# Softmax sums by products with ones on TensorE, in place of ScalarE's accumulators, in an eight-core stack of attention layers

## The chip, the cores and the metric

The kernel runs on all 8 cores of one Trainium2 chip. Two cores share one of the four sequences of the batch; both compute the first three layers of it whole, and the last layer for their own 128 of its 256 rows. No core waits for another. The metric is the device time in microseconds (us) of the slowest core. A core has five engines with queues of their own: TensorE (PE in the profile; its weight loads are PEld), VectorE (DVE), ScalarE (ACT), GpSimd (POOL) and SyncE (SP), which starts the transfers. They wait for one another by semaphores.

## The reference

Four layers follow one another on x (4 x 256 x 128). Each has one or two attentions of 16 heads (8 in layer 2), with masks or added biases, and norms and small products around them; layer 2 ends in a recurrence over the 256 rows.

```python
score = softmax(energy / sqrt(dk))          # over the 256 keys of a row, for each head
out = einsum('bhst,bhtk->bhsk', score, V)
x1 = layernorm(x + out, g, b)
x2 = layernorm(x1 + attention(x1, context), g, b)
...
s = silu(s @ A.T) + u_t                     # layer 2, for each of 256 rows
```

What matters here is the softmax's division: out is the sum over the keys of exp(score - max) times V, divided by the sum over the keys of exp(score - max).

## The kernel before, in words

A tile is 128 rows of the sequence, and a job is one attention on one tile. There are twelve: L0S, L0C, L1C, L1S and L2A, each on tiles 0 and 1 (phase 1), then, after the recurrence, L3S and L3C on the core's own tile (phase 3). A job runs over groups of four heads: four groups with 16 heads, two with 8, so 44 groups in all. The job of L0S on tile 0 sees only 128 keys; the others 256.

A group goes through five stations, which the functions below show. `core_scores` (PE) writes the scores of its four heads to two PSUM banks. `core_max` (DVE) takes the row maxima, two heads at a time; with a bias it also adds it and writes the sum to SBUF. `core_exp` (ACT, L1124) takes one exponential of 128x256 for each head, and lets ACT's accumulator give the row's sum: that is a second instruction, ACTIVATION_READ_ACCUMULATOR. `core_turn` (PE, L860) transposes the exponentials, and `core_keep` (ACT L1137, DVE L1247) copies them to SBUF. `core_values` (PE, L880) multiplies them with V: the array's 128 columns are used as four tiles of 32, one for each head of the group, and eight products of 32x128 (two chunks of 128 keys for four heads) add to one PSUM tile, `mixed`, which is features x rows.

The sums come out as rows x heads, but are wanted as features x rows. So once a job's last exponentials are done, three steps put them there: `invert` (DVE: L1439 takes the reciprocal of 128x16, L1440 spreads it to 128x128), `spread` (PE: L904 transposes it, and ACT copies it to `inverse_rows`, L1159), and `normalize` (DVE, L1445) multiplies `mixed` by it into `ZT`. `normalize` opens the chain of small steps that ends the layer on that tile (output projection, norm, next projections).

The order of work is fixed at build time. `Plan` walks the groups and places the small steps of the two tiles between the stations, by two strings of digits (`FILLS1`, `EARLY1`; `FILLS3`, `EARLY3`) and by a model of the engines' clocks (`Clock`), which picks the PSUM bank of each small step and says how many filler products (`keep_warm`, L790: 128x512 on zeros, never read) stand ahead of a step on which PE is expected to wait. Every engine then issues its own part of that one order, strictly in turn. `beside_core` puts `invert` ahead of the transposes of a job's last group, and `spread` behind them. The first product of a job into `mixed` waits until the job before has been normalized:

```python
before = plan.done[f"normalize {plan.jobs[n - 1][0].name}", plan.lanes[n - 1]]
steps_done({before.lane: before.k})
```

Of the kernel before, what the change touches and what calls it, by code (L numbers as in the profile page):

```python
# [20 lines left out]
P = 128  # L21
B = 4
CORES = 8
S = 256
# [138 lines left out]
def background(s):  # L163
# [23 lines left out]

ON_PE = {"spread", "l0_ln1", "l0_ln2", "project", "lengths", "mask_keys", "turn", "l0_fc1", "l0_fc2", "out_projection", "out_side",
         "ff1", "ff2", "l2_in", "l2_u", "mod", "mod_out", "target"}
ON_ACT = {"spread", "turn", "l0_fc1", "ff1", "l2_in", "mod"}  # L190

# [20 lines left out]
class Step:  # L212


    def __init__(self, name, lane, job, counts, bank, before):
# [28 lines left out]
        if self.norms:  # L244
# [5 lines left out]

PE_STEP = {"spread": 0.12, "l0_ln1": 0.12, "l0_ln2": 0.12, "project": 0.25, "lengths": 0.45, "turn": 0.12, "l0_fc1": 0.25, "l0_fc2": 0.25, "out_projection": 0.25,
           "out_side": 0.25, "ff1": 0.45, "ff2": 0.9, "l2_in": 0.25, "l2_u": 0.25, "mod": 0.45, "mod_out": 0.25, "target": 0.25,
           "mask_keys": 0.25}
ACT_STEP = {"spread": 0.3, "turn": 0.3, "l0_fc1": 0.35, "ff1": 0.7, "l2_in": 0.35, "mod": 0.3}
DVE_STEP = {"project": 0.35, "lengths": 1.1, "invert": 0.3, "normalize": 0.3, "l0_ln1": 0.9, "l0_ln2": 0.9, "l0_fc2": 0.9,
            "out_projection": 0.9, "out_side": 0.3, "l1_ln2": 0.9, "ff2": 1.2, "l2_ln_x": 0.6, "l2_ln_base": 0.6,
# [16 lines left out]
class Clock:  # L273
# [41 lines left out]
    def step(self, st, others):  # L315
        bank = st.bank
        before = self.lane_before[st.lane] if st.after < st.k - 1 else self.lane[st.lane]
        self.lane_before[st.lane] = self.lane[st.lane]
        w, t = st.what, max(before, others) + SIGNAL
        wide = st.operand  # L320
        if st.on_pe:
            t = self.on_pe(max(t, self.bank[bank] + SIGNAL), 0.86 if wide else PE_STEP[w]) + DRAIN
        if w == "normalize":
            t = max(t, self.pe + DRAIN)
        if w == "invert":
            t = max(t, self.act)
        if w in ON_ACT:
            self.act = t = max(self.act, t) + ACT_STEP[w]
        elif wide:
            if st.upper:  # L330
                self.act = t = max(self.act, t) + 0.55
                self.dve = t = max(self.dve, t + SIGNAL) + 0.65
            else:
                start = max(self.dve, t)
                self.bank[bank] = start + 0.65
                self.dve = t = start + 1.8
        else:
            start = max(self.dve, t)
            if st.on_pe and st.early:
                self.bank[bank] = start + 0.3  # L340
            self.dve = t = start + DVE_STEP[w] + 0.25 * st.norms
        if st.on_pe and not st.early:
            self.bank[bank] = t
        if st.norms:
            t += POOL_NORM - 0.25
        self.lane[st.lane] = t
        return t


class Plan:  # L350
# [5 lines left out]
    def __init__(self, jobs, first, behind, fills, early):  # L356
# [19 lines left out]
        while at < len(self.groups):  # L376
# [4 lines left out]
            if ahead == at + 1 and ahead < len(self.groups) and next(self.early) == "1":  # L381
                self.scores(ahead)
                ahead += 1
            last = m == jobs[n][0].groups - 1
            if last:
                self.beside_core("invert", n)
            self.part("turn", at)
            self.held.discard(at)
            if last:
                self.beside_core("spread", n)  # L390
            self.fill()
# [23 lines left out]
    def beside_core(self, what, n):  # L415

        a, s = self.jobs[n]
        queue = [[], []]
        queue[s] = [(f"{what} {a.name}", n)]
        self.pop(s, queue)  # L420

# [115 lines left out]
def build(nc, t):  # L537

    ctx = ExitStack()
    with ctx:  # L540
# [83 lines left out]
        probs_t = [sb(f"probs_t{i}", [P, 4 * S]) for i in range(2)]  # L624
        sums = [sb(f"sums{i}", [P, 16]) for i in range(TILES)]
        inverse_rows = sb("inverse_rows", [P, S])
        inverse = [sb(f"inverse{i}", [P, P]) for i in range(TILES)]
# [70 lines left out]
        def tile_values(a, s):  # L698
            n = SPREAD * a.heads + SPREAD - a.width
            return values[a][:, s * n:(s + 1) * n]  # L700

        def head_values(a, s):

            return tile_values(a, s)[:, SPREAD - a.width:].rearrange("p (h d) -> p h d", h=a.heads)[:, :, 0:a.width]
# [46 lines left out]

        CONSTS_MADE = 10

        @block.gpsimd
        def _(pool):
            pool.memset(filler[:, :], 0.0).then_inc(consts_made, 1)  # L756
            pool.memset(ones[:, :], 1.0).then_inc(consts_made, 1)
            pool.memset(q_row0[:, :, :], 0.0).then_inc(consts_made, 1)

# [32 lines left out]
        def tensor_phase(pe, ph, plan, sig, need):  # L792
# [71 lines left out]
            def core_values(n, m):  # L864
# [9 lines left out]
                for c in range(chunks):  # L874
                    for pos in range(4):
                        if c == 0 and pos % 2 == 0:
# [6 lines left out]
                                         start=(m == 0 and c == 0), stop=(m == a.groups - 1 and c == chunks - 1),  # L883
                                         skip_group_check=True)
                last.then_inc(sig["mixed_ready"], 1)

            def lane_step(st):
# [12 lines left out]

                if a is not None and w not in ("lengths", "spread"):
                    need("l0_rest" if a is L0C else a.layer)
                if w == "spread":
                    last = pe.transpose(out[:, 0:P], inverse[s][:, :], ident[:, :])  # L904
                elif w in ("l0_ln1", "l0_ln2"):
                    last = pe.transpose(out[:, 0:P], tile(feat["ZT"], s), ident[:, :])
# [199 lines left out]
        def scalar_phase(act, ph, plan, sig, need):  # L1106
            last_group = plan.jobs[-1], plan.jobs[-1][0].groups - 1

            def core_exp(n, m):
# [6 lines left out]
                for pos in range(4):  # L1116
# [5 lines left out]
                    else:  # L1122
                        src = probs[gi % 2][:, pos, :]
                    last = act.activation(probs[gi % 2][:, pos, 0:seen], src, ACT.Exp,  # L1124
                                          bias=minus_max[:, gi % 2, pos:pos + 1], scale=-1.0 if a.added else 1.0,
                                          accum_out=sums[s][:, head(a, m, pos):head(a, m, pos) + 1])
                    if pos % 2 == 1:
# [12 lines left out]
            def lane_step(st):  # L1140
# [16 lines left out]
                act.wait_ge(sig[f"product_ready{st.lane}"], st.product)  # L1157
                if w == "spread":
                    last = act.activation(tile(inverse_rows, s), src[:, 0:P], ACT.Copy)  # L1159
                elif w == "turn":  # L1160
                    last = act.activation(tile(feat[st.args[1]], s), src[:, 0:P], ACT.Copy)  # L1161
# [46 lines left out]
        def vector_phase(dve, ph, plan, sig, need, link, done):  # L1208
# [127 lines left out]
            for at, (kind, n, m) in enumerate(plan.order):  # L1336
# [93 lines left out]
                elif w == "mask_keys":  # L1430
# [215 lines left out]
```

## Time and profile before

| | |
|---|---|
| median of 3 runs | 287.71 us (286.92 to 288.34) |
| the profiled execution | 287.16 us; span of its slowest core 285.3 us (cores 277.6 to 285.3) |
| PE busy | 238.9 us, 84% of the span |
| DVE busy | 177.3 us, 62% |
| ACT busy | 152.6 us, 53% |
| POOL busy | 20.8 us, 7% |
| chain that ended last | PE 41%, DVE 29%, ACT 18%, issue 7% |

The profile is of the slowest core. PE's busy time contains the filler products (L790, 57.9 us into `turned`), so its 84% is not all work that is needed. The chain is the row of instructions that ended last, followed back from the end: the time of an instruction that is not on it is covered by something else. A TensorE product of float32 appears as two records, so eight products of `core_values` are a piece of x16.

### The profile page before, as it was taken

How to read it: one execution, taken by the hardware profiler on the slowest of the kernel's cores; microseconds unless marked ns; L12 is line 12 of the kernel's file. 1: busy time of each engine (PE TensorE's matmuls, PEld its weight loads, DVE VectorE, ACT ScalarE, POOL GpSimd, SP SyncE). 2: the span in 40 equal slices, each digit the busy share in tenths (PEclk: the TensorE clock that was granted, in tenths of full speed). 3: DMA queues.
4: the chain of work that ended last, by engine and by line, in shares of the span. 5: the costliest groups of instructions: out<-in, count | busy, mean ns of one | idle time of the engine just before them, and what ended most of it. 6: DMA issues, size and time to landing. Idle time of an engine off the chain costs nothing.

```text
span 285.3 us, 5733 instructions; the slowest of 8 cores (277.6 to 285.3 us)
## 1 busy us (share of the span) xinstructions
PE 238.9 (84%) x2020; PEld 157.4 (55%) x2020; DVE 177.3 (62%) x616; ACT 152.6 (53%) x527; POOL 20.8 (7%) x60
## 2 busy tenths in 40 slices
PE   5988869898879878788898888977879996997993
PEld 2556548555646645646565454653649755653542
DVE  1365968878889688786666827667350276646632
ACT  2226646315667458458788861364427838526731
POOL 7000010011101101100000204110110000010011
PEclk9999977999999999995999999999598998899999
DMA  6999995000000000700000000000000000000000
GB/s 124 174 326 282 347 334 204 2 0 0 3 0 3 2 0 0 291 7 2 1 2 1 2 0 1 2 1 2 1 0 2 0 2 0 3 0 1 2 0 17
DMA packets 3921, 15.32 MB, mean 54 GB/s; under 512 B 944, under 2 KB 2608, under 8 KB 2992
## 3 DMA queue, kind: packets, MB, share of 16 engines
q1 hardware_dynamic: 3888, 14.90, 17.4%
q8 instruction: 18, 0.29, 0.4%
q14 instruction: 15, 0.12, 0.1%
HBM read 14.83 MB, written 0.07 MB: 52 GB/s over the span
## 4 chain that ended last, share of the span: by engine, by line
PE 41%; DVE 29%; ACT 18%; issue 7%; DMA 2%; POOL 1%; SPq 0%; POOLq 0%; DVEq 0%; ACTq 0%
ACT probs L1124 12%; PE turned L860 8%; PE chain_ps L899 7%; PE scores L899 6%; PE mixed L880 5%; DVE probs L1226 4%; DVE minus_max_raw L1231 3%; PE turned L790 3%; PE scores L842 3%; ACT probs_t L1137 2%; DVE whole L1307 2%; ACT upper L1152 2%; DVE stacked_q L1314 2%; PE scores L1018 2%; PE turned L1020 2%
## 5 line engine op out<-in xcount | busy, mean ns | idle before, releaser
L1124 ACT ACTIVATE probs<-probs,minus_max 128x256 f32<-128x256 f32 x96 | 47.7, 497 | 22.1 <-DVE minus_max L1226 17.4
L790 PE MATMUL turned<-filler 128*128 128x512 bf16 x218 | 57.9, 392 | 1.3 <-POOL filler L756 1.3
L860 PE MATMUL turned<-ident,probs 128*128 128x128 f32 x336 | 51.1, 294 | 6.6 <-ACT probs L1124 6.6
L1124 ACT ACTIVATE probs<-scores,minus_max 128x256 f32<-128x256 f32 (+1 forms) x80 | 35.2, 461 | 31.8 <-DVE minus_max L1235 22.5
L860 PEld LDWEIGHTS turned<-ident,probs 128*128 128x128 f32 x336 | 38.7, 148 | 18.5 <-ACT probs L1124 12.9
L1137 ACT ACTIVATE probs_t<-turned 128x512 f32<-128x512 f32 (+1 forms) x60 | 33.2, 577 | 10.8 <-PE turned L860 10.6
L790 PEld LDWEIGHTS turned<-filler 128*128 128x128 bf16 x218 | 20.2, 101 | 21.2 <-issue 4.5
L1226 DVE CUSTOM_DVE_ANT_0 probs<-scores,bias 128x256 f32<-128x256 f32 x64 | 23.7, 419 | 9.3 <-PE scores L842 9.2
L1247 DVE COPY probs_t<-turned 128x512 f32<-128x512 f32 (+1 forms) x28 | 18.2, 650 | 15.6 <-PE turned L860 15.3
L779 POOL TENSOR_TENSOR variance<-moments,eps 128x1 f32<-128x1 f32 x21 | 4.1, 194 | 259.2 <-DVE moments L1262 259.2
L1231 DVE TENSOR_REDUCE minus_max_raw<-scores 128x2 f32<-128x512 f32 (+1 forms) x32 | 19.8, 618 | 3.6 <-PE scores L842 3.6
L880 PE MATMUL mixed<-probs_t,x_values 128*32 128x128 f32 x288 | 16.0, 289 | 6.7 <-ACT probs_t L1137 4.9
L1124 ACT ACTIVATION_READ_ACCUMULATOR probs<-probs,minus_max 128x1 f32 x96 | 18.0, 187 | 0.0
L1124 ACT ACTIVATION_READ_ACCUMULATOR probs<-scores,minus_max 128x1 f32 x80 | 17.2, 214 | 0.0
L880 PEld LDWEIGHTS mixed<-probs_t,x_values 128*32 128x32 f32 x288 | 8.2, 112 | 13.0 <-ACT probs_t L1137 7.9
L1226 DVE CUSTOM_DVE_ANT_0 probs<-scores,added 128x256 f32<-128x256 f32 x32 | 11.5, 420 | 2.0 <-PE scores L842 2.0
L783 POOL TENSOR_TENSOR rstd<-variance,minus_half 128x1 f32<-128x1 f32 x21 | 11.7, 555 | 1.6
L1020 PE MATMUL turned<-filler 128*64 128x224 bf16 x42 | 11.3, 281 | 0.0
L1152 ACT ACTIVATE upper<-chain_ps 128x512 fp32r<-128x512 f32 x9 | 5.4, 599 | 10.2 <-PE chain_ps L899 10.1
L880 PE MATMUL mixed<-probs_t,values_l0c 128*32 128x128 f32 x192 | 8.9, 279 | 2.2 <-ACT probs_t L1137 1.8
L1161 ACT ACTIVATE XT<-chain_ps 128x128 f32<-128x128 f32 x9 | 2.5, 279 | 14.5 <-PE chain_ps L909 14.5
L1018 PE MATMUL scores<-h_over_u,w 128*64 128x86 f32 (+1 forms) x56 | 8.7, 256 | 1.7 <-DVE h_over_u L1506 1.7
(259 smaller groups left out, 388.3 us busy)
## 6 DMA issues: line engine op xcount, KB each, us to landing
bias<-in_bias SPq DMA_DIRECT2D x4, 2048.0 KB, 25.6
w_l<-in_w_l SPq DMA_DIRECT2D x2, 1024.0 KB, 15.2
rows<-in_rows SPq DMA_DIRECT2D x1, 1728.0 KB, 15.9
rows<-in_rows SPq DMA_DIRECT2D x1, 448.0 KB, 7.1
w_l<-in_w_l SPq DMA_DIRECT2D x1, 384.0 KB, 16.3
w_l<-in_w_l SPq DMA_DIRECT2D x1, 320.0 KB, 4.8
w_l<-in_w_l SPq DMA_DIRECT2D x1, 192.0 KB, 4.4
w<-in_w SPq DMA_DIRECT2D x1, 192.0 KB, 17.1
```

The costliest lines, as they stand in the source:

```text
L783: pool.tensor_tensor(rstd[st.lane][:, :], variance[st.lane][:, :], minus_half[:, :], ALU.pow)\
L790: pe.matmul(out, filler[:, 0:P], filler[:, :], start=True, stop=True)
L860: last = pe.transpose(turned[:, half, q * S + c * P:q * S + (c + 1) * P], probs[gi % 2][:, 2 * half + q, c * P:(c + 1) * P], ident[:, :])
L880: last = pe.matmul(mixed[SPREAD * pos:SPREAD * (pos + 1), 0:P], tile_values(a, c)[:, at:at + SPREAD], probs_t[gi % 2][:, pos * S + c * P:p ...
L899: return pe.matmul(out[:, at:at + width], lhs, rhs, start=start, stop=stop)
L1018: pe.matmul(z_bank[s][:, 0:end - first], w64[:, 0:NS], h_over_u[i % 2][:, first:end], start=True, stop=True)\
L1020: pe.matmul(turned[0:NS, 0, 0:SCAN_FILLER], filler[:, 0:NS], filler[:, 0:SCAN_FILLER], start=True, stop=True)
L1124: last = act.activation(probs[gi % 2][:, pos, 0:seen], src, ACT.Exp, bias=minus_max[:, gi % 2, pos:pos + 1], scale=-1.0 if a.added else 1. ...
L1137: act.activation(kept_part(probs_t[gi % 2][:, part * 512:(part + 1) * 512], a, s), kept_part(turned[:, part, :], a, s), ACT.Copy).then_inc ...
L1226: last = dve.tensor_tensor_reduce(probs[par][:, pos, :], src[:, pos, :], added_l3[a] if a.bias is None else pair_bias[a.bias, s][:, m, pos ...
L1231: last = dve.tensor_reduce(out[:, par, half], src[:, half, :], axis=AX.X, op=ALU.max, negate=True)
L1247: dve.tensor_copy(kept_part(probs_t[gi % 2][:, 512:1024], a, s), kept_part(turned[:, 1, :], a, s))\
```

## The change

The exponentials no longer use the accumulator. In its place `core_values` issues, behind the group's eight products with V, eight more of the same shape, whose weights are a window of zeros and ones (`ones_windows`, made by POOL at the start), into columns 128 to 255 of `mixed`: there every feature's row gets the sum of its own head. `normalize` then takes the reciprocal of that 128x128 block and multiplies. `invert`, `spread` and `beside_core` go. `Clock` gets 1.2 in place of 0.3 for `normalize`.

```diff
-DVE_STEP = {"project": 0.35, "lengths": 1.1, "invert": 0.3, "normalize": 0.3, ...
+DVE_STEP = {"project": 0.35, "lengths": 1.1, "normalize": 1.2, ...
...
-            last = m == jobs[n][0].groups - 1
-            if last:
-                self.beside_core("invert", n)
             self.part("turn", at)
             self.held.discard(at)
-            if last:
-                self.beside_core("spread", n)
             self.fill()
...
+        def ones_window(a, m):
+            window = ones_windows[a.width]
+            return window[:, SPREAD - a.width * (m + 1):2 * SPREAD - a.width * (m + 1)]
...
-        CONSTS_MADE = 10
+        CONSTS_MADE = 16
...
+            for w, window in ones_windows.items():
+                pool.memset(window[:, 0:SPREAD - w], 0.0).then_inc(consts_made, 1)
+                pool.memset(window[:, SPREAD - w:SPREAD], 1.0).then_inc(consts_made, 1)
+                pool.memset(window[:, SPREAD:], 0.0).then_inc(consts_made, 1)
...
+                for c in range(chunks):
+                    for pos in range(4):
+                        last = pe.matmul(mixed[SPREAD * pos:SPREAD * (pos + 1), P:2 * P], ones_window(a, m),
+                                         probs_t[gi % 2][:, pos * S + c * P:pos * S + (c + 1) * P],
+                                         start=False, stop=(m == a.groups - 1 and c == chunks - 1),
+                                         skip_group_check=True)
                 last.then_inc(sig["mixed_ready"], 1)
...
-                if w == "spread":
-                    last = pe.transpose(out[:, 0:P], inverse[s][:, :], ident[:, :])
...
                     last = act.activation(probs[gi % 2][:, pos, 0:seen], src, ACT.Exp,
-                                          bias=minus_max[:, gi % 2, pos:pos + 1], scale=-1.0 if a.added else 1.0,
-                                          accum_out=sums[s][:, head(a, m, pos):head(a, m, pos) + 1])
+                                          bias=minus_max[:, gi % 2, pos:pos + 1], scale=-1.0 if a.added else 1.0)
...
-                if w == "spread":
-                    last = act.activation(tile(inverse_rows, s), src[:, 0:P], ACT.Copy)
...
-                elif w == "invert":
-
-                    dve.wait_ge(sig["probs_ready"], 2 * plan.base[st.job + 1])
-                    link(dve.reciprocal(sums[s][:, 0:a.heads], sums[s][:, 0:a.heads]))
-                    last = dve.tensor_copy(inverse[s][:, :].rearrange("p (h d) -> p h d", h=a.heads),
-                                           sums[s][:, 0:a.heads].unsqueeze(2).to_broadcast([P, a.heads, a.width]))
                 elif w == "normalize":
 
                     dve.wait_ge(sig["mixed_ready"], plan.base[st.job + 1])
-                    last = dve.tensor_tensor(tile(feat["ZT"], s), mixed[:, 0:P], tile(inverse_rows, s), ALU.mult)
+                    link(dve.reciprocal(inverse[s][:, :], mixed[:, P:2 * P]))
+                    last = dve.tensor_tensor(tile(feat["ZT"], s), mixed[:, 0:P], inverse[s][:, :], ALU.mult)
```

The plan moves with it. On PE, at the end of the job L1C on tile 0, the rows were (`mixed` is the product with V, `turned` the transposes, `wide_k_l1s` the keys' projection of L1S):

```order
L880 MATMUL mixed<-probs_t,values_l1c 32x128 x8
L860 MATMUL turned<-ident,probs 128x128 x8
L904 MATMUL chain_ps<-ident,inverse 128x128
L899 MATMUL scores<-XT,wide_k_l1s 128x128 x4
L880 MATMUL mixed<-probs_t,values_l1c 32x128 x8
L899 MATMUL chain_ps<-w_l,CMT 128x128
```

and are now

```order
L874 MATMUL mixed<-probs_t,values_l1c 32x128 x8
L881 MATMUL mixed<-probs_t,ones_windows 32x128 x8
L854 MATMUL turned<-ident,probs 128x128 x8
L899 MATMUL chain_ps<-XT,wide_k_l1s 128x128 x4
L874 MATMUL mixed<-probs_t,values_l1c 32x128 x8
L881 MATMUL mixed<-probs_t,ones_windows 32x128 x8
```

The transposing product between the job's last transposes and the next projection is gone, and each product with V has eight products with ones behind it. On PE, in the job L2A on tile 1, the rows were

```order
L860 MATMUL turned<-ident,probs 128x128 x8
L880 MATMUL mixed<-probs_t,values_l2a 32x128 x8
L860 MATMUL turned<-ident,probs 128x128 x8
L904 MATMUL chain_ps<-ident,inverse 128x128
L899 MATMUL scores<-w_l,ZT 128x128
L880 MATMUL mixed<-probs_t,values_l2a 32x128 x8
L790 MATMUL turned<-filler 128x512 x2
```

and are now

```order
L854 MATMUL turned<-ident,probs 128x128 x8
L784 MATMUL chain_ps<-filler 128x512 x5
L874 MATMUL mixed<-probs_t,values_l2a 32x128 x8
L881 MATMUL mixed<-probs_t,ones_windows 32x128 x8
L854 MATMUL turned<-ident,probs 128x128 x8
L899 MATMUL chain_ps<-w_l,ZT 128x128
L874 MATMUL mixed<-probs_t,values_l2a 32x128 x8
L881 MATMUL mixed<-probs_t,ones_windows 32x128 x8
L784 MATMUL turned<-filler 128x512 x5
```

Five fillers now stand ahead of that job's first product into `mixed`, and five in place of two behind its last; over the whole plan the fillers go from 234 to 267. On DVE the same place read (`probs_t` is `core_keep`'s copy, `ZT` is `normalize`)

```order
L1231 TENSOR_REDUCE minus_max<-scores 128x2 x4
L1247 COPY probs_t<-turned 128x512
L1445 TENSOR_TENSOR ZT<-mixed,inverse_rows 128x128
L1439 RECIPROCAL sums<-sums 128x8
L1440 COPY inverse<-sums 128x128
L1247 COPY probs_t<-turned 128x512
```

and now reads

```order
L1226 TENSOR_REDUCE minus_max<-scores 128x2 x4
L1242 COPY probs_t<-turned 128x512
L1434 RECIPROCAL inverse<-mixed 128x128
L1435 TENSOR_TENSOR ZT<-mixed,inverse 128x128
L1242 COPY probs_t<-turned 128x512
```

The small reciprocal and its spreading copy, which stood ahead of the copy that feeds the product with V, are gone, and a reciprocal of 128x128 stands directly ahead of `ZT`.

## Rows read from the trace of the kernel before

**Rows 1.** The page, the chain that ended last: shares of the span by line.

```profile
ACT probs L1124 12%; PE turned L860 8%; PE chain_ps L899 7%; PE scores L899 6%; PE mixed L880 5%; DVE probs L1226 4%; DVE minus_max_raw L1231 3%; PE turned L790 3%; PE scores L842 3%; ACT probs_t L1137 2%; DVE whole L1307 2%; ACT upper L1152 2%; DVE stacked_q L1314 2%; PE scores L1018 2%; PE turned L1020 2%
```

**Rows 2.** Groups by line, ACT: count, busy us, mean ns, idle before, releaser.

```profile
L1124 ACT ACTIVATE probs<-probs,minus_max 128x256 f32<-128x256 f32 x96 | 47.7, 497 | 22.1 <-DVE minus_max L1226 17.4 <-DVE minus_max L1235 4.6
...
L1124 ACT ACTIVATION_READ_ACCUMULATOR probs<-probs,minus_max 128x1 f32 x96 | 18.0, 187 | 0.0
...
L1168 ACT ACTIVATE hidden<-chain_ps,cols 128x128 f32<-128x128 f32 x4 | 1.3, 365 | 1.8 <-PE chain_ps L899 1.8
```

**Rows 3.** Timeline of ACT inside one group of L1C: start us, duration us.

```profile
125.64 0.50 ACT L1124 ACTIVATE probs<-probs,minus_max 128x256 f32<-128x256 f32 x1
126.04 0.19 ACT L1124 ACTIVATION_READ_ACCUMULATOR probs<-probs,minus_max 128x1 f32 x1
126.13 0.50 ACT L1124 ACTIVATE probs<-probs,minus_max 128x256 f32<-128x256 f32 x1
```

**Rows 4.** Timeline of ACT: two ACTIVATEs in a row without an accumulator.

```profile
170.75 0.63 ACT L1168 ACTIVATE hidden<-chain_ps,cols 128x128 f32<-128x128 f32 x2 [1.02 <-PE chain_ps L899]
```

**Rows 5.** Waits over the whole span: us in total, times, longest.

```profile
ACT probs L1124 <- DVE minus_max L1235: 27.1, 17, 4.7
...
PEld chain_ps L899 <- DVE ZT L1445: 2.1, 4, 0.8
PEld mixed L880 <- DVE ZT L1445: 2.0, 1, 2.0
...
PEld chain_ps L906 <- DVE ZT L1445: 1.8, 2, 0.9
```

**Rows 6.** Timeline of PE: eight products with V (x16) of one group of L0C.

```profile
83.33 0.38 PEld L880 LDWEIGHTS mixed<-probs_t,values_l0c 128*32 128x32 f32 x16
83.33 0.65 PE L880 MATMUL mixed<-probs_t,values_l0c 128*32 128x128 f32 x16
```

**Rows 7.** The chain in order of time: first and last of 17 pieces of L880.

```profile
23.77 0.43 PE mixed L880 x8
...
269.97 0.65 PE mixed L880 x16
```

**Rows 8.** The chain in order of time: one passage of invert and spread, in L0C.

```profile
81.63 0.26 DVE sums L1439
...
81.92 0.24 DVE inverse L1440
...
82.20 0.33 PE chain_ps L904
```

**Rows 9.** Groups by line, DVE: the reciprocals by shape.

```profile
L1439 DVE RECIPROCAL sums<-sums 128x16 f32<-128x16 f32 x10 | 2.5, 249 | 1.2 <-ACT probs L1124 1.1
...
L1439 DVE RECIPROCAL sums<-sums 128x8 f32<-128x8 f32 x2 | 0.4, 200 | 0.3 <-ACT probs L1124 0.3
```

**Rows 10.** Timeline of DVE, job L1C on tile 0: normalize, then the first maximum.

```profile
101.90 0.29 DVE L1445 TENSOR_TENSOR ZT<-mixed,inverse_rows 128x128 f32<-128x128 f32 x1
102.27 0.42 DVE L1226 CUSTOM_DVE_ANT_0 probs<-scores,bias 128x256 f32<-128x256 f32 x1
```

**Rows 11.** The cores: span, mean granted clock of TensorE.

```profile
core 2: 277.6 us, clock 0.987
core 3: 285.3 us, clock 0.952
```

**Rows 12.** Windows of core 3: PE, PEld, DVE, ACT, POOL busy, then the clock.

```profile
128.00:135.00 7.00, 5.99 (x40) 4.60 (x38) 5.01 (x23) 5.58 (x19) 0.00 (x0) 0.51 0.01 2
200.00:206.00 6.00, 5.34 (x45) 3.90 (x46) 2.50 (x9) 2.76 (x6) 0.68 (x2) 0.50 0.00 1
```

**Rows 13.** Timeline, PE ahead of L2A's first product into mixed on tile 1.

```profile
200.66 1.08 PE L880 MATMUL mixed<-probs_t,values_l2a 128*32 128x128 f32 x16 [1.75 <-DVE inverse L1440]
```

**Rows 14.** Timeline of the start: POOL's last small constants, PE's first needed product.

```profile
2.25 0.13 POOL L766 MEMSET eps<- 128x1 f32 x2
...
3.85 0.42 PE L909 MATMUL chain_ps<-ident,X 128*128 128x128 f32 x1
```

More of the change, by code:

```diff
@@ L186 @@
               "out_projection l3s": ("l3_g1", "X1"), "out_projection l3c": ("l3_g2", "X2"), "ff2 l3c": ("l3_g3", "O")}
-ON_PE = {"spread", "l0_ln1", "l0_ln2", "project", "lengths", "mask_keys", "turn", "l0_fc1", "l0_fc2", "out_projection", "out_side",
+ON_PE = {"l0_ln1", "l0_ln2", "project", "lengths", "mask_keys", "turn", "l0_fc1", "l0_fc2", "out_projection", "out_side",
          "ff1", "ff2", "l2_in", "l2_u", "mod", "mod_out", "target"}
-ON_ACT = {"spread", "turn", "l0_fc1", "ff1", "l2_in", "mod"}
+ON_ACT = {"turn", "l0_fc1", "ff1", "l2_in", "mod"}
 READS_EARLY = {"l0_ln1", "l0_ln2", "out_projection", "l0_fc2", "ff2"}
@@ L247, in __init__ @@
         self.others = {}
-PE_STEP = {"spread": 0.12, "l0_ln1": 0.12, "l0_ln2": 0.12, "project": 0.25, "lengths": 0.45, "turn": 0.12, "l0_fc1": 0.25, "l0_fc2": 0.25, "out_projection": 0.25,
+PE_STEP = {"l0_ln1": 0.12, "l0_ln2": 0.12, "project": 0.25, "lengths": 0.45, "turn": 0.12, "l0_fc1": 0.25, "l0_fc2": 0.25, "out_projection": 0.25,
            "out_side": 0.25, "ff1": 0.45, "ff2": 0.9, "l2_in": 0.25, "l2_u": 0.25, "mod": 0.45, "mod_out": 0.25, "target": 0.25,
            "mask_keys": 0.25}
-ACT_STEP = {"spread": 0.3, "turn": 0.3, "l0_fc1": 0.35, "ff1": 0.7, "l2_in": 0.35, "mod": 0.3}
-DVE_STEP = {"project": 0.35, "lengths": 1.1, "invert": 0.3, "normalize": 0.3, "l0_ln1": 0.9, "l0_ln2": 0.9, "l0_fc2": 0.9,
+ACT_STEP = {"turn": 0.3, "l0_fc1": 0.35, "ff1": 0.7, "l2_in": 0.35, "mod": 0.3}
+DVE_STEP = {"project": 0.35, "lengths": 1.1, "normalize": 1.2, "l0_ln1": 0.9, "l0_ln2": 0.9, "l0_fc2": 0.9,
             "out_projection": 0.9, "out_side": 0.3, "l1_ln2": 0.9, "ff2": 1.2, "l2_ln_x": 0.6, "l2_ln_base": 0.6,
@@ L324, in step @@
             t = max(t, self.pe + DRAIN)
-        if w == "invert":
-            t = max(t, self.act)
         if w in ON_ACT:
@@ L413, in __init__ @@
             self.pop(lane)
[L415 to L420, printed above, removed]
     def ready(self, a, s):
@@ L624, in build @@
         probs_t = [sb(f"probs_t{i}", [P, 4 * S]) for i in range(2)]
-        sums = [sb(f"sums{i}", [P, 16]) for i in range(TILES)]
-        inverse_rows = sb("inverse_rows", [P, S])
+        ones_windows = {w: sb(f"ones_windows{w}", [P, 2 * SPREAD - w]) for w in (8, 16)}
         inverse = [sb(f"inverse{i}", [P, P]) for i in range(TILES)]
@@ L899, in product @@
                     return pe.matmul(out[:, at:at + width], lhs, rhs, start=start, stop=stop)
-                if a is not None and w not in ("lengths", "spread"):
+                if a is not None and w != "lengths":
                     need("l0_rest" if a is L0C else a.layer)
-                if w == "spread":
-                    last = pe.transpose(out[:, 0:P], inverse[s][:, :], ident[:, :])
-                elif w in ("l0_ln1", "l0_ln2"):
+                if w in ("l0_ln1", "l0_ln2"):
                     last = pe.transpose(out[:, 0:P], tile(feat["ZT"], s), ident[:, :])
@@ L1157, in lane_step @@
                 act.wait_ge(sig[f"product_ready{st.lane}"], st.product)
-                if w == "spread":
-                    last = act.activation(tile(inverse_rows, s), src[:, 0:P], ACT.Copy)
-                elif w == "turn":
+                if w == "turn":
                     last = act.activation(tile(feat[st.args[1]], s), src[:, 0:P], ACT.Copy)
```

## The prediction

> **What bounds the kernel now.** I read the chain that ended last first, by line [rows 1]. No line holds more than 12%: the chain goes from engine to engine and back, some thousand pieces in 285.3 us. The reader is to see that the kernel is bound by a loop of short handovers (scores, maxima, exponentials, transposes, copy, product with V, scores again), and that a microsecond saved counts only where the chain passes. The exponentials hold 12% of the span, 34.2 us; the products with V hold 5%, 13.1 us in 17 pieces [rows 1, 7]. Then I read the waits: ACT waits for DVE's maxima (27.1 us in 17 waits at one line alone), so ACT is not saturated [rows 5]. Last, the cores: core 3 needs 285.3 us at a mean granted clock of 0.952, core 2 277.6 at 0.987, with the same work [rows 11]; core 3's PE stands at 1.2 GHz for nearly all of 128 to 135 and 200 to 206 us [rows 12].
>
> **The exponentials without accumulators.** The accumulator's read lasts 187 ns [rows 2], but that is not what it costs. One ACTIVATE starts at 125.64, its read at 126.04, the next ACTIVATE at 126.13 [rows 3]: 0.49 us from start to start, and 0.09 behind the read's start. Without a read, ACTIVATEs overlap: two of 0.365 took 0.63 together, an overlap of 0.10 [rows 2, 4]. So an exponential of 0.497 should follow the one before after 0.40, and the change saves 0.09 of 0.49. With the read's whole duration as the price the sum would be 4.1 us smaller, which is a rival below. On the chain stand 34.2 / 0.49 = 70 exponentials: 70 x 0.09 = 6.3 us at most. A group's second pair cannot start before DVE has its maxima, and ACT already waits for those [rows 5], so I take 6 tenths: **-3.8 us**. Ends: 0 (DVE decides everywhere) and 70 x 0.187 = 13.1.
>
> **The products with ones.** Eight more products a group, 16 records, in the same tiles and with the same moving data as the eight with V. Those took 0.38 us of weight loads and 0.65 from first start to last end [rows 6]; more of the same without a change of layout should cost the loads' pace, 0.40 (0.2 for the four groups of L0S on tile 0, with half the keys); at 1.2 GHz twice that. All 44 groups: 40 x 0.40 + 4 x 0.2 = 16.8 us of PE. Behind them in PE's queue stand the next group's transposes, for which ACT and DVE wait, so they are on the path wherever the product with V is: 17 pieces, of which the first two are short [rows 7]: 2 x 0.2 + 15 x 0.40 = **+6.4 us**. Ends: 0 and 16.8. Elsewhere PE waits for a copy or stands in fillers; if that cover goes, the rest of the 16.8 comes due.
>
> **What goes.** `invert` and `spread` are on the chain wherever DVE is late: DVE's reciprocal 0.26, copy 0.24, PE's transpose 0.33, with PE's next projection or scores queued behind [rows 8]. In order of time the chain holds six such pairs on DVE (3.0 us), ten transposes (2.5) and two of ACT's copies (0.5): **-6.0 us**. What is late next there is PE itself or the projection's operand on DVE, mostly at once, so I subtract nothing.
>
> **The large reciprocal.** It has no row. By the two small ones it costs 200 ns for 8 columns and 249 for 16 [rows 9], 6.1 ns a column; 128 columns: 249 + 112 x 6.1 = 0.93 us. Ends: 0.29, the multiplication of the same shape [rows 10], and 8 x 0.249 = 2.0, if all of it grew with the columns. I take 0.93, since its slope is of the same instruction, and with the wait between it and the multiplication 1.0. The page "VectorE: DVE Perf Modes" of the Trainium skill (Walkthrough: the 8-slice pipeline in each mode) says that reciprocals iterate with a repeat count of 8, which at the 0.96 GHz that "Trainium Kernel Development and Optimization" (NeuronCore Architecture) gives would be about 1.2 us, an estimate by those pages; it speaks against this change, and the term below would be 10.2 in place of 8.0. The small reciprocal could run early, while the last group was still on its way; the large one needs `mixed` complete, so it opens the chain of small steps. Where PE waited for `ZT` already, it is on the path whole: 4 + 1 + 2 = 7 of the 12 jobs [rows 5]. In an eighth, the next job's first maximum starts on DVE right behind `ZT` [rows 10], and is pushed back. 8 x 1.0 = **+8.0 us**. Ends: 8 x 0.29 = 2.3 and 12 x 2.0 = 24.
>
> **The clock.** Ahead of L2A's first product on tile 1 PE waited 1.75 us for `invert`, and the stretch behind it ran at 1.2 GHz [rows 12, 13]. The new plan has five fillers there and no such wait. At full clock, up to half of the 5.34 us that PE was busy there, 2.7, comes back; some of it is cover for others, so I take half: **-1.3 us**. Ends: 0 and -2.7.
>
> **At no cost:** POOL's six more constants (its small ones end at 2.4 us, and a few tenths more are hidden, as PE's first needed product starts at 3.85 for its data [rows 14]); the other fillers, which stand where the new normalize makes PE wait; the small steps that change PSUM banks; ACT's twelve copies, beyond the two counted. If a filler's wait is not there, it delays what follows on PE.
>
> **Sum:** -3.8 + 6.4 - 6.0 + 8.0 - 1.3 = +3.3 us. Against the profiled execution (span 285.3, device time 287.16) that is 290.5; the median of the three runs is 0.55 above that execution, so the forecast is **291.0 us**, 1.1% slower. A measurement of this kernel can tell about 0.5% (1.4 us) from no change.
>
> **Rivals.**
> *The clock holds.* Core 3 loses 7.7 us to core 2, at a lower granted clock [rows 11]. If 16.8 us more products, and shorter waits for ACT, keep PE going where it dropped to 1.2 GHz, the slowest core ends as core 2 does: 4.6 (the sum without the clock's term) - 7.7 = -3.1, **284.6 us**, faster. It decides whether 128 to 135 and 200 to 206 run at 2.4 GHz [rows 12]. For it: core 2, with the same order of work, ran at 0.987. Against it: the reciprocal makes PE wait anew at each job's end. The page "TensorE: Matmul & The Clock Gate" of the Trainium skill (Part 1) says that the throttled state is the default and activity releases it; core 3's rows at 0.51 and 0.50 do not contradict it, and by it the change helps. Chance 0.18.
> *The terms cancel.* If the read costs its whole 187 ns, the first term is 70 x 0.187 x 0.6 = -7.9 in place of -3.8: sum -0.8, **286.9 us**, no change. Against it: rows 3 and 4. The same comes out where three or four reciprocals are covered. Chance 0.20.
> *PE becomes the bound.* The other 27 groups' products come on the path as ACT gets faster: half of the remaining 10.4 us, and two more reciprocals: 5.2 + 2.0 = +7.2, **298 us**. For it: five of the lines with the largest shares of the chain are PE's [rows 1]. Against it: PE's waits for copies and the fillers. Chance 0.14.
>
> **How the numbers follow.** My forecast has 0.48; its own range is 288.8 to 294.5 (ends of the reciprocal at seven to nine jobs, and of the products at ten to twenty groups). Slower by over 0.5%: 0.48 + 0.14 = 0.62; within: 0.20; faster: 0.18. The range runs from the clock's rival, 284.5, to PE's, 298; perhaps 1.5 in 10 lie outside.
>
> **What would show it.** The exponentials' reads gone, starts about 0.40 us apart where ACT runs without a wait; the new products at about 0.40 us a group behind those with V; twelve reciprocals of about 0.93 us, with waits of PE for `ZT` about 1 us longer; five fillers and no wait of 1.75 us in L2A; PE's share of the chain up, DVE's up or equal, ACT's down. The forecast is wrong if the reciprocal takes under 0.5 us, if the starts of exponentials are 0.3 us apart, or if core 3's span follows its clock up.

## The result, and the profile after

The changed kernel takes 292.75 us (median of 4 runs, 291.45 to 294.09), the kernel before 288.02 beside it: a ratio of 1.0169, 95% interval 1.0112 to 1.0225. It is slower by 4.7 us; 291.0 was forecast.

The chain that ended last, shares of the span by engine and by line [rows 1], in the page of the changed kernel:

```profile
PE 50%; DVE 28%; ACT 10%; issue 7%; DMA 2%; POOL 1%; SPq 0%; POOLq 0%; DVEq 0%; ACTq 0%
PE turned L854 10%; PE chain_ps L899 9%; ACT probs L1122 6%; PE mixed L874 6%; PE scores L899 5%; PE mixed L881 4%; PE turned L784 4%; DVE probs L1221 4%; DVE inverse L1434 4%; PE scores L836 3%; DMA w_l<-in_w_l 2%; DVE minus_max_raw L1226 2%; DVE stacked_q L1309 2%; ACT probs_t L1134 2%; ACT upper L1149 2%
```

ACT fell from 18% to 10%, PE rose from 41% to 50%: the exponentials (12% before) gave their place to the transposes, the products with ones (L881) and the large reciprocals (L1434). The groups by line show what one instruction costs (count, busy us, mean ns, idle before and releaser):

```profile
L1122 ACT ACTIVATE probs<-probs,minus_max 128x256 f32<-128x256 f32 x96 | 40.7, 498 | 29.2 <-DVE minus_max L1221 20.4 <-DVE minus_max L1230 8.8
...
L881 PE MATMUL mixed<-probs_t,ones_windows 128*32 128x128 f32 x672 | 30.3, 278 | 0.0
...
L1434 DVE RECIPROCAL inverse<-mixed 128x128 f32<-128x128 f32 x12 | 11.5, 956 | 8.5 <-PE mixed L881 8.4
```

The reciprocal lasts 956 ns; 0.93 us was worked out from the small ones [rows 9]. By the page "VectorE: DVE Perf Modes" of the Trainium skill (Walkthrough: the 8-slice pipeline in each mode), with its repeat count of 8, the estimate was 1.2 us; the trace decides for less, (956 - 249) / 112 = 6.3 ns a column.

ACT's timeline in L1C (start, duration) answers [rows 3]:

```profile
112.63 1.71 ACT L1122 ACTIVATE probs<-probs,minus_max 128x256 f32<-128x256 f32 x4 [0.39 <-DVE minus_max L1221]
```

Four exponentials take 1.71 us, the last of them 0.50, so the starts are (1.71 - 0.50) / 3 = 0.40 us apart, as forecast, in place of 0.49. The chain in order of time (start, length) shows a group of L3C, where [rows 7] had 0.65 us of L880 alone:

```profile
269.22 0.57 PE mixed L874 x16
269.80 0.44 PE mixed L881 x16
```

So a group's products with ones cost 0.44 us of PE; 0.40 was forecast. The waits (us in total, times, longest) of PE for `ZT` [rows 5]:

```profile
PEld chain_ps L899 <- DVE ZT L1435: 2.8, 4, 0.9
PEld chain_ps L904 <- DVE ZT L1435: 2.5, 2, 1.6
...
PEld mixed L874 <- DVE ZT L1435: 2.2, 2, 1.6
```

These three grew from 5.9 to 7.5 us in all, far from 1 us for each reciprocal: the new fillers stand where the rest of the wait would be. With the planner's old cost of `normalize`, and so 242 fillers in place of 267 (e4 below), the same three are 5.2, 2.2 and 3.1, 10.5 us in all. In L2A on tile 1 the timeline of PE, where [rows 13] had 1.75 us of waiting for `invert`, now reads:

```profile
202.91 1.24 PE L784 MATMUL chain_ps<-filler 128*128 128x512 bf16 x5
205.25 0.65 PE L874 MATMUL mixed<-probs_t,values_l2a 128*32 128x128 f32 x16 [1.10 <-DVE ZT L1435]
```

Five fillers, and then a wait of 1.10 us for `ZT`. But PE runs at full clock there, and in the stretch that answers to 128 to 135 us: PE, PEld, DVE, ACT and POOL busy, then the granted clock, which was 0.51 and 0.50 [rows 12]. The third line is a stretch where it does not:

```profile
132.00:140.00 8.00, 7.53 (x104) 5.49 (x102) 7.15 (x28) 6.41 (x15) 0.00 (x0) 1.00 0.01 3
205.00:211.00 6.00, 5.34 (x82) 3.67 (x83) 3.24 (x9) 2.08 (x3) 0.74 (x2) 1.00 0.00 0
40.00:47.00 7.00, 5.46 (x51) 3.73 (x50) 4.30 (x14) 1.66 (x4) 0.84 (x2) 0.67 0.98 332
```

Read every 5 us in the kernel before, all eight cores had a lowered clock between 195 and 206 us and five of them between 125 and 135; of the changed kernel none in L2A, and one near 130. Between 40 and 50 us it is the other way round: all eight cores of the changed kernel have a lowered clock there, three of the kernel before. Here are its core nearest to full clock and its slowest one [rows 11]:

```profile
core 3: 286.4 us, clock 0.993
...
core 7: 292.3 us, clock 0.975
```

Its best core needs 286.4 us, where the kernel before needed 277.6 at 0.987. So the work became longer by about 10 us, and the clock gave back about half; both are estimates. To part the two, a line was laid through 88 spans and mean clocks of cores of the kernel before (eleven executions): a core whose mean clock is lower by 0.01 is later by 2.2 us, and at full clock the span is 275.5. With that slope the changed kernel has 285.5 at full clock. The table below gives this span for each kernel, and in brackets the one that a line through its own cores gives, since the slopes of single kernels differ (1.5 to 3.2). The two lie up to 1.8 us apart, so a difference of less than 2 us between two kernels is not shown; and the line puts down to the clock whatever makes a core late together with a lower clock.

### The profile page after: what moved, and what is told of

Same layout as the page of the kernel before. It is cut to its first block, busy times and chain, and to the rows that moved or that the text cites. A ratio compares the mean times of both kernels' runs of the same rounds, so it can differ in the third digit from the quotient of the medians.

```text
span 292.3 us, 6906 instructions; the slowest of 8 cores (286.4 to 292.3 us)
## 1 busy us (share of the span) xinstructions
PE 256.4 (88%) x2713; PEld 173.6 (59%) x2713; DVE 183.8 (63%) x604; ACT 134.9 (46%) x339; POOL 21.1 (7%) x66
## 4 chain that ended last, share of the span: by engine, by line
PE 50%; DVE 28%; ACT 10%; issue 7%; DMA 2%; POOL 1%; SPq 0%; POOLq 0%; DVEq 0%; ACTq 0%
PE turned L854 10%; PE chain_ps L899 9%; ACT probs L1122 6%; PE mixed L874 6%; PE scores L899 5%; PE mixed L881 4%; PE turned L784 4%; DVE probs L1221 4%; DVE inverse L1434 4%; PE scores L836 3%; DMA w_l<-in_w_l 2%; DVE minus_max_raw L1226 2%; DVE stacked_q L1309 2%; ACT probs_t L1134 2%; ACT upper L1149 2%
## 5 line engine op out<-in xcount | busy, mean ns | idle before, releaser
L784 PE MATMUL turned<-filler 128*128 128x512 bf16 x243 | 63.6, 391 | 1.3 <-POOL filler L746 1.3
L1122 ACT ACTIVATE probs<-probs,minus_max 128x256 f32<-128x256 f32 x96 | 40.7, 498 | 29.2 <-DVE minus_max L1221 20.4
L1122 ACT ACTIVATE probs<-scores,minus_max 128x256 f32<-128x256 f32 (+1 forms) x80 | 29.4, 454 | 34.7 <-DVE minus_max L1230 27.2
L784 PEld LDWEIGHTS turned<-filler 128*128 128x128 bf16 x243 | 22.8, 102 | 23.4 <-issue 4.6
L881 PE MATMUL mixed<-probs_t,ones_windows 128*32 128x128 f32 x672 | 30.3, 278 | 0.0
L881 PEld LDWEIGHTS mixed<-probs_t,ones_windows 128*32 128x32 f32 x672 | 22.8, 112 | 0.1
L1434 DVE RECIPROCAL inverse<-mixed 128x128 f32<-128x128 f32 x12 | 11.5, 956 | 8.5 <-PE mixed L881 8.4
L836 PE MATMUL scores<-x_keys,stacked_q 32*128 32x256 f32 (+1 forms) x80 | 9.9, 338 | 0.3 <-issue 0.3
L836 PEld LDWEIGHTS scores<-x_keys,stacked_q 32*128 32x128 f32 x80 | 6.1, 195 | 6.5 <-issue 6.4
L818 PE MATMUL scores<-length_mask,ident 128*128 128x256 bf16 (+1 forms) x64 | 9.4, 272 | 0.4 <-DVE length_mask L1423 0.4
```

What stands on the lines that cost most here:

```text
L784: pe.matmul(out, filler[:, 0:P], filler[:, :], start=True, stop=True)
L836: last = pe.matmul(scores[:, bank + u, v * S:v * S + seen], stacked_q[a, s][at:at + a.tall, j, :].bitcast(F32R), stacked_k[a][at:at + a.ta ...
L881: last = pe.matmul(mixed[SPREAD * pos:SPREAD * (pos + 1), P:2 * P], ones_window(a, m), probs_t[gi % 2][:, pos * S + c * P:pos * S + (c + 1 ...
L1434: link(dve.reciprocal(inverse[s][:, :], mixed[:, P:2 * P]))
```

## Experiments

The ratio is to the kernel before, timed beside each; a difference in device time is that of two ratios, times 288.

| kernel | ratio (95% interval) | span at full clock (own slope) | median clock of its cores |
|---|---|---|---|
| before | 1 | 275.5 (275.5) | 0.971 |
| changed | 1.0169 (1.0112 to 1.0225) | 285.5 (284.7) | 0.981 |
| e1: changed, no products with ones | 0.9966 (0.9931 to 1.0002) | 276.8 (278.4) | 0.972 |
| e2: changed, no reciprocals | 0.9898 (0.9826 to 0.9970) | 279.6 (279.7) | 0.999 |
| e3: changed, reads put back | 1.0402 (1.0318 to 1.0486) | 291.0 (290.6) | 0.978 |
| e4: changed, planner's old cost of normalize | 1.0154 (1.0088 to 1.0220) | 284.0 (282.3) | 0.985 |
| e5: before, no invert and spread | 0.9800 (0.9778 to 0.9822) | 273.4 (274.6) | 0.975 |
| e6: before, no reads | 0.9578 (0.9546 to 0.9611) | 270.1 (270.1) | 0.988 |
| e7: changed, neither ones nor reciprocals | 0.9609 (0.9584 to 0.9634) | 271.1 (271.5) | 0.992 |
| e8: changed, ones behind the transposes | 1.0437 (1.0413 to 1.0461) | 292.3 (292.4) | 0.974 |
| e9: before, no reads, no invert and spread | 0.9515 (0.9462 to 0.9568) | 266.9 (268.0) | 0.980 |
| e10: changed, ones ahead of the transposes | 1.0297 (1.0240 to 1.0354) | 290.3 (290.2) | 0.987 |
| e11: changed, half the fillers | 1.0440 (1.0387 to 1.0493) | 283.7 (285.5) | 0.942 |
| e12: before, half the fillers | 1.0154 (1.0018 to 1.0291) | not used | 0.916 |

**The products with ones (e1).**

```diff
-                for c in range(chunks):
-                    for pos in range(4):
-                        last = pe.matmul(mixed[SPREAD * pos:SPREAD * (pos + 1), P:2 * P], ones_window(a, m),
...
-                    link(dve.reciprocal(inverse[s][:, :], mixed[:, P:2 * P]))
+                    link(dve.reciprocal(inverse[s][:, :], mixed[:, 0:P]))
```

> The changed kernel without its 672 records of products with ones; the reciprocal is taken of the products with V (so the softmax's sums are left out; same shape, same place, same plan). Measured so far: the kernel before 288.0 us, the changed one 292.75 (ratio 1.017). By the forecast's term (+6.4 us, 17 groups on the path): 286.4 us, ratio 0.994. Theory now (PE became the bound, the products are on the path in most of the 44 groups, since the chain of the changed kernel holds 37 pieces of them, 11.2 us): 11 us less, 281.7, ratio 0.978. Rival (the products only fill time in which PE waited anyway, and the loss is in the plan's new fillers and the reciprocal): within 2 us of the changed kernel, above 290.7, ratio above 1.009.

Measured: 0.9966, 5.8 us less than the changed kernel in device time (2.03% of 288), a little short of the forecast's 6.4 and far from the theory's 11; 8.7 less at full clock, or 6.3 by the kernels' own slopes. Its mean clock is lower (0.972 against 0.981): five cores fall near 160 to 170 us, where the changed kernel has none. The products are on the path, and without them the clock falls more.

**The reciprocals (e2).**

```diff
-                    link(dve.reciprocal(inverse[s][:, :], mixed[:, P:2 * P]))
                     last = dve.tensor_tensor(tile(feat["ZT"], s), mixed[:, 0:P], inverse[s][:, :], ALU.mult)
```

> The changed kernel without its twelve reciprocals of 128x128: normalize multiplies by a constant of the same shape (the division is left out; the products with ones run as before, and nothing reads them). By the forecast's term (8 of 12 on the path, 1.0 us each): 8.0 less than the changed kernel's 292.75, 284.75, ratio 0.989. If all twelve are on the path: 12 x 1.0 = 12 less, 280.75, ratio 0.975. Rival (PE is the bound around the jobs' ends, so that the reciprocal is hidden behind its products): 3 less or nothing, above 289.7, ratio above 1.006.

Measured: 7.8 us less in device time, what the forecast's term said. But only 5.9 of it is work at full clock (5.0 by own slopes). The rest is the clock; three of its cores:

```profile
core 1: 279.3 us, clock 0.999
core 2: 280.5 us, clock 1.000
core 3: 280.4 us, clock 1.000
```

Without the reciprocals, the three waits for `ZT` of the result shrink from 7.5 to 1.4 us (core 2), six of the eight cores have a mean clock of 0.999 or more, and between 40 and 50 us two cores fall in place of the changed kernel's eight.

**The accumulators' reads (e3 and e6).** e3 puts `accum_out=sums[...]` back into the changed kernel, e6 takes it out of the kernel before:

```diff
                     last = act.activation(..., bias=minus_max[:, gi % 2, pos:pos + 1], scale=...,
-                                          accum_out=sums[s][:, head(a, m, pos):head(a, m, pos) + 1])
```

> The changed kernel with the accumulators' reads put back behind all 176 exponentials; nothing uses these sums. By the forecast's term (0.09 us each, 42 of them on the path): 3.8 more than the changed kernel's 292.75, 296.5, ratio 1.030. If a read costs its whole 187 ns where ACT decides: 8 more, 300.7, ratio 1.044. Theory now (with the products with ones PE decides where ACT did, so the reads' removal gave little back): 0 to 2 more, 293 to 294.7, ratio 1.017 to 1.023.

> The kernel before without the accumulators' reads; invert takes the reciprocal of a constant of the same shape, so the softmax's sums are left out. Forecast's term: -3.8, 271.7 at full clock. If the reads cost here what putting them back into the changed kernel cost (5.8 at full clock): 269.7. Rival (here DVE decides, and its maxima come no earlier): within 1.5 of 275.5.

Measured: with the reads 6.7 us more (5.5 at full clock), without them 12.2 less (5.4 at full clock). In work the two agree, at 1.4 times the forecast's 3.8; the theory that PE had taken ACT's place, so that reads are nearly free, is wrong. The rest of the 12.2 is the clock. Windows of one core of e6, in the places of [rows 12], and of one of e3:

```profile
122.00:129.00 7.00, 5.30 (x47) 3.02 (x49) 6.58 (x32) 4.47 (x11) 0.00 (x0) 1.00 0.02 6
194.00:200.00 6.00, 4.55 (x51) 2.98 (x53) 3.40 (x14) 2.98 (x6) 0.74 (x2) 1.00 0.00 1
```

```profile
129.00:136.00 7.00, 5.65 (x54) 4.31 (x54) 5.57 (x21) 6.02 (x22) 0.00 (x0) 0.76 0.01 2
204.00:212.00 8.00, 6.20 (x87) 4.31 (x89) 4.19 (x11) 5.52 (x18) 0.24 (x2) 1.00 0.01 2
```

With the reads the clock falls again between 129 and 140, on seven of e3's eight cores; without them no core of e6 loses it in either place. In L2A, e6 still waits for `invert` ahead of the product of [rows 13], and keeps the clock:

```profile
194.88 0.64 PE L883 MATMUL mixed<-probs_t,values_l2a 128*32 128x128 f32 x16 [1.38 <-DVE inverse L1442]
```

**The plan (e4).** `"normalize": 1.2` goes back to 0.3.

> The changed kernel with the planner's cost of normalize put back from 1.2 to 0.3: banks and fillers of the small steps then fall nearly as in the kernel before, and the work is the same. The chain of the changed kernel holds 17.5 us of fillers, that of the kernel before 8.7 to 9.6. Rival (the new plan's fillers and banks are the loss): half or more of those 8 us come back, 288.7 or less, ratio 1.002 or less. Theory (the fillers stand where PE would wait for the reciprocal anyway): within 1.5 us of the changed kernel, 291.2 to 294.2, ratio 1.012 to 1.022.

Measured: 1.0154, no difference in device time; 1.5 us less at full clock (2.4 by own slopes). The new fillers and banks are a small part of the loss.

**Invert and spread (e5, e9), and what is left (e7).** e5 takes both steps out of the kernel before, e9 the reads too; e7 is e1 and e2 together.

```diff
-            if last:
-                self.beside_core("invert", n)
             self.part("turn", at)
             self.held.discard(at)
-            if last:
-                self.beside_core("spread", n)
```

> The kernel before without its invert and spread (small reciprocal, spreading copy, transposing product, ACT's copy); normalize multiplies by a constant of the same shape, so the division is left out; the accumulators' reads stay. Spans are compared at full clock: a line through the spans and granted clocks of all cores of all runs so far gives 275.5 us for the kernel before and 285.0 for the changed one. Forecast's term: -6.0, 269.5 at full clock. Theory now (with all four terms measured one by one, 8 less without the products with ones, 5.4 less without the reciprocals, 5.8 more with the reads, the removal of invert and spread can have given nothing): within 1.5 of 275.5. Rival (the removal gives its 6 us here, and the loss is an interplay in the changed kernel): 268.5 to 271.

> The kernel before without the accumulators' reads and without invert and spread; normalize multiplies by a constant, so sums and division are left out. One by one these gave -5.4 and -2.2 us at full clock, from 275.5. If they add: 267.9, and then the 271.2 of the changed kernel without products with ones and reciprocals, which does the same work, is the price of its plan: 3.3. If they share one path (the rival: invert waits for the last read, so taking either away gives much of the same): 270 to 271.5, and the plan costs 1 or less.

> The changed kernel without its products with ones and without its reciprocals: normalize multiplies by a constant, so sums and division are left out. If the two terms add, 285.0 - 8.2 - 5.4 = 271.4 at full clock. If each hides part of the other (with the products gone DVE's reciprocal is on the path in more jobs), less than that: 268 to 270. If they share the same path (either alone opens it), more: 274 to 277. By the forecast's terms (before -3.8 -6.0): 265.7.

Measured: e5 -2.1 us at full clock, between its theory and its rival (-0.9 by its own slope); e9 -8.6 (the sum of e5 and e6 is -7.5); e7 271.1 where 271.4 was worked out. At full clock the terms add within the 2 us to which a difference is known. In device time e5 gives 5.8: none of its cores has a lowered clock in L2A, where all eight had one. One reason why so little work came back shows in the passage of [rows 8]. The ends of that passage in the chain before (start, length), and the chain of e5:

```profile
79.75 0.61 DVE whole L1307
...
85.04 0.30 DVE ZT L1445
```

```profile
77.64 0.61 DVE whole L1303
78.25 0.14 issue
78.39 0.30 PE chain_ps L905
78.69 0.89 PE turned L856 x8
79.58 0.44 PE scores L820 x4
...
82.08 0.30 DVE ZT L1441
```

Before, from that `whole` to `ZT` the chain took 85.04 - 79.75 = 5.29 us, along DVE through L1439 and L1440 [rows 8]; now it takes 4.44, but along PE's small step and the transposes, which had been nearly as late. This passage gives 0.85 us. Between cores of the two kernels with mean clocks of 0.987 and 0.988, five of the stretches from one start of `ZT` to the next are shorter by 0.4 to 1.2 us; those of L1S are not, and the one behind L2A is longer by 1.7, as e5's core has the clock lowered in it (0.66 between 205 and 210 us). A second reason is possible and untested: without the two steps the planner puts in 242 fillers for 234, and fillers into `turned` hold 5.2% of the chain of e5's core where they held 3.1%.

e9 to e7 is the new plan without its reciprocals, 267 fillers for 242 and other banks: 4.2 us at full clock (3.5 by own slopes). That fillers put where a wait was expected cost time when the wait is not there would explain it; fillers and banks were not varied apart. With the reciprocals in place the plan costs 1.5 to 2.4 (e4).

**Where the products with ones stand (e8, e10).** In e8 a group's products follow the next group's transposes, in e10 they come directly ahead of them; a job's last group is as before. (The two fillers fewer in e10 change nothing: its trace has 267, as the changed kernel.)

```diff
+                    if m > 0:
+                        core_sums(n, m - 1)
                     core_turn(n, m)
```

> The changed kernel with the products with ones of a job's groups but the last issued behind the next group's transposes, where PE waits for the copy, instead of ahead of them. The same work, and the plan's fillers unchanged. Theory (they stand ahead of the transposes for which ACT and DVE wait): half or more of their 8 us come back, 281 or less at full clock, device time 289 or less. Rival (PE is full in the loop, and where in it they stand makes no difference): within 1.5 of 285.0 at full clock, 291 to 294 in device time.

> The changed kernel with the products with ones of a job's groups but the last directly ahead of the next group's transposes, where PE waits for exponentials, and two fillers fewer at each such place that has them (one group's products last as long as two fillers). The same work otherwise. Behind the transposes they cost 7.3 us more at full clock, since small steps and scores stand there. If the wait for the exponentials covers them: 280 or less at full clock, 288 or less in device time. If PE comes to the transposes late already, where they stand ahead of them makes no difference: 284 to 286 and 291 to 294.

Measured: both slower, by 6.8 and 4.8 us at full clock; both expectations failed. Without products there are 276.8, so they cost 15.5 us in e8 and 13.5 in e10, against 8.7 directly behind the products with V (14.0, 11.8 and 6.3 by own slopes). In e10 the products of only eight groups stand apart from those with V; of the other groups, nothing stands between the products with V and the next transposes, or they are a job's last. Here is PE's timeline on core 3 at one of them, in the changed kernel and in e10:

```profile
107.60 0.72 PE L874 MATMUL mixed<-probs_t,values_l1c 128*32 128x128 f32 x14
...
108.17 0.69 PE L881 MATMUL mixed<-probs_t,ones_windows 128*32 128x128 f32 x14
108.79 1.04 PE L784 MATMUL turned<-filler 128*128 128x512 bf16 x4
110.12 0.30 PE L907 MATMUL chain_ps<-ident,X 128*128 128x128 f32 x1 [0.29 <-DVE whole L1302]
110.26 1.05 PE L854 MATMUL turned<-ident,probs 128*128 128x128 f32 x8
```

```profile
111.18 0.83 PE L874 MATMUL mixed<-probs_t,values_l1c 128*32 128x128 f32 x16
111.93 1.04 PE L784 MATMUL turned<-filler 128*128 128x512 bf16 x4
113.70 0.30 PE L914 MATMUL chain_ps<-ident,X 128*128 128x128 f32 x1 [0.73 <-DVE whole L1312]
113.93 0.65 PE L888 MATMUL mixed<-probs_t,ones_windows 128*32 128x128 f32 x16
114.51 1.09 PE L854 MATMUL turned<-ident,probs 128*128 128x128 f32 x8
```

In both, PE has to wait for DVE's `whole` ahead of a small step. In the changed kernel the products fill part of that wait (0.29 left of it), and from the products with V to the transposes are 2.66 us; in e10 they stand behind the wait (0.73), and it is 3.33. Of these 0.67 us, 0.44 are the longer wait. Another 0.14 are pace: on their own the products hold PE for 0.58 us (113.93 to 114.51), behind those with V for 0.44. Eight times 0.67 would be 5.4, near the 4.8 of e10. In e8 the products of some thirty groups stand on their own, and 30 x 0.14 = 4.2 of its 6.8 us would be pace. The lost cover is the smaller part: PE's idle time, span less busy time of one core near full clock, is 43.5 us without the products (e1), 34.1 in the changed kernel, 35.4 in e8 and 36.3 in e10.

**The fillers (e11, e12).** `FILLED_SHARE` goes from 0.8 to 0.4, `FILLED_SHARE3` from 0.9 to 0.45.

> The changed kernel with half the fillers (the planner fills 0.4 in place of 0.8 of a wait that it expects, 0.45 in place of 0.9 after the recurrence: 122 in place of 267). All other work and its order as before. In the changed kernel's trace many fillers end where the next product follows at once, 17.5 us of them on the chain, so theory: 3 to 6 us less at full clock, 279 to 282; in device time 287 to 290 if the granted clock stays near 0.98. Rival (the fillers are what holds the clock at the jobs' ends, where PE waits for the reciprocal): half or more of that is lost to the clock, mean granted clock 0.97 or less, device time 291 or more.

> The kernel before with half the fillers, by the same two numbers (107 in place of 234). Its chain holds 9 us of them. Theory (it has fewer of them on the path): 1 to 3 us less at full clock, 272.5 to 274.5; its clock, which already falls at three or four places, falls further: device time 286 to 291. Rival (the fillers overrun here as much): 3 us or more less at full clock, and 285 or less in device time.

Measured: in e11 the rival; in e12 neither (1.0154, some 292 us, above the theory's 291, where the rival wanted 285 or less). The changed kernel with half the fillers takes 4.4% more than the kernel before, 7.8 us more than with all of them. Two of its cores, to be read beside those of the result:

```profile
core 0: 298.9 us, clock 0.926
...
core 3: 293.2 us, clock 0.950
```

Whether the work shrank is not shown: 1.8 us by the common slope, nothing by its own (285.5), so far are its clocks from 1. So about all of the 7.8 us lost, or more, is the clock's. e12 was slower too, with the median clock at 0.916. That the chain passes through fillers does not say that they cost: here they paid. No kernel of this study that computes the whole result beats the kernel before.

## Why the prediction was right, and where it was not

The time was right, within 1.75 us, but by luck: the work grew by twice what was forecast, and the clock gave back three to four times what was forecast. The steps at full clock, in the order before, e6, e9, e7, e1, changed:

| step | forecast | measured | by own slopes |
|---|---|---|---|
| exponentials without accumulators | -3.8 | -5.4 (e6) | -5.4 |
| invert and spread gone | -6.0 | -3.2 (e9); -2.1 alone (e5) | -2.1; -0.9 |
| reciprocal, with the plan that covers it | +8.0 | +4.2 + 5.7 = +9.9 (e7, e1) | +3.5 + 6.9 = +10.4 |
| products with ones | +6.4 | +8.7 | +6.3 |
| work, together | +4.6 | +10.0 | +9.2 |
| clock | -1.3 | 4.7 - 10.0 = -5.3 | -4.5 |
| time | +3.3 | +4.7 | +4.7 |

*Exponentials.* The pace was right, 0.40 us; the share on the path was too small. 5.4 / 0.09 = 60: as much as if 60 of the 70 exponentials on the chain had counted, not 6 in 10.

*Invert and spread.* This is the largest error in the work. "What is late next there is PE itself or the projection's operand on DVE, mostly at once, so I subtract nothing": what is late next is earlier by far less than what goes. Ten transposes and six pairs on the chain were 5.5 us of it, and 1 to 3 came back; in the passage shown 0.85. How much the planner's eight more fillers took of the rest stays open.

*Reciprocal.* Its length (0.956 for 0.93) was right. Taken out alone it gives 7.8 us of device time, as good as the term of 8.0, but 5.9 us of work and the rest clock. Eleven of the twelve stand on the chain of the slowest core, 10.6 us, so here too less came back than the chain held. The new plan, whose fillers the forecast put down at no cost, is 1.5 to 2.4 of the work (e4), or about 4 where there is no reciprocal to cover.

*Products with ones.* 0.44 us a group in place of 0.40, and 8.7 / 0.44 = 20 groups' worth in place of 17, or 14 by own slopes: that the forecast's 17 was too few is not shown. Of all 44 (40 x 0.44 + 4 x 0.22 = 18.5 us) about half is covered by waits that PE had anyway: its idle time is 43.5 us without the products and 34.1 with them.

*The clock.* The stretch in L2A came back, as forecast, though not by a wait that vanished (1.10 us of it are there still, 1.38 in e6, which keeps the clock as well). Missed was that the stretch at 128 to 135 us comes back too, by the reads: it is gone without them (e6) and back with them (e3). Missed as well was what the reciprocal costs in clock between 40 and 50 us (eight cores, two in e2). The page "TensorE: Matmul & The Clock Gate" of the Trainium skill (Part 1) says that activity releases the throttle; e11 (fillers halved, 0.942) and e2 (waits for `ZT` down to 1.4 us, 0.999) agree.

*The rivals.* "The clock holds" was half true: 4.5 to 5.3 of its 7.7 us, against work that had grown by twice the forecast's sum. "PE becomes the bound" had the direction of the chain (PE 50%) and part of its products, but not its 298 us. "The terms cancel" did not come: the reads gave more than 3.8 us of work, but not the 7.9 it needed. What this leaves open is which single wait drops the clock near 128 us; no run varied one wait alone there. Open as well is why products with ones on their own hold PE longer than behind those with V.

## What to carry to other kernels

Where several engines are late by nearly the same amount, price a removed step by the distance to the next late one, not by its length on the chain: here 5.5 us on the chain were worth 1 to 3. Where a granted clock differs between runs or cores, part work from clock before judging an edit: lay a line through the spans and clocks of all cores, and ask of each edit whether it lengthens or shortens PE's waits. And try the place of added work in an in-order queue: ahead of a wait that the queue already has it can fill the wait, and right behind products of its own shape it held PE for 0.44 us a group in place of 0.58. The same products cost about 9, 13 or 15 us by their place alone.

## What was not expected of the hardware

176 accumulator reads, each 0.09 us from start to start, were worth 12.2 us of device time in the kernel before (4.2%), of which less than half is their work (5.4); the rest is the clock of another engine, TensorE. Eight products of 32x128 hold TensorE for 0.44 us behind eight of the same shape, and for 0.58 on their own. Half of the fillers gone, which compute nothing, cost the changed kernel 7.8 us, at a mean clock of 0.942 in place of 0.981.
